# An adaLN block on one core: the first layer norm moved from ScalarE to GpSimd, all 24 turns written out

## The chip, the core and the metric

The kernel runs on one core of a Trainium2 chip. A core has five engines that each work through an instruction stream of their own: TensorE (PE, matmuls and transposes), VectorE (DVE), ScalarE (ACT), GpSimd (POOL) and SyncE (SP, here for transfers only). They are held together by semaphores. The metric is the time of one execution on the device in microseconds.

## The reference

Input x has 16 batches of 256 tokens with 128 features, all in float32. Six vectors per batch (sa, ca, ga, sb, cb, gb) come from a small modulation matmul.

```python
h = _layernorm(x) * (1 + ca) + sa
x = x + ga * attn(h)        # linear attention, 16 heads of 8: relu(q), relu(k), v, silu(u);
                            # out = q (k^T v), normed per head, times u, times Wo
h = _layernorm(x) * (1 + cb) + sb
x = x + gb * ffn(h)         # 8 experts of width 512, the best one per token, gelu, weighted

def _layernorm(x, axis=-1, eps=1e-05):
    m = jnp.mean(x, axis=axis, keepdims=True)
    v = jnp.var(x, axis=axis, keepdims=True)
    return (x - m) / jnp.sqrt(v + eps)
```

## The kernel before, in words

The kernel has two parts. The first runs the attention and the routing for each batch and ends with the tokens scattered, as rows of 386 words, into a table in HBM that is ordered by expert. The second takes 39 tiles of 128 rows from that table through their experts and scatters the results into the output.

The first part is a software pipeline of 24 turns (0 to 23). In turn t, step k is done for batch t - k, if there is such a batch: step 0 takes the statistics of x, step 1 computes 1/sqrt (eight links of a chain on VectorE) and shift = -mean * inv, step 2 applies the first layer norm and projects, steps 3 to 5 are attention and its output projection, step 6 does the statistics of the second norm, step 7 applies it and computes the router's logits, step 8 ranks the tokens, counts their rows and scatters them. Every engine has its own function `turn(t)` with the steps in an order written by hand, and works in that order. `turns()` calls it: turns 0 to 7 written out, turns 8 to 15 as a loop of two laps of four turns, turns 16 to 23 written out. Sixteen batches make steps 2 run in turns 2 to 17.

What the change and the prediction touch:

- **The first layer norm (L578 to L583).** ScalarE computes xn = x * inv + shift for the two halves (128 tokens each) of a batch, one ACTIVATE each, at the top of its turn. It waits for `shift_done` of the turn before (L577). The two halves raise `xn_done`.
- **TensorE (L1089 to L1094).** The first thing of its turn is to wait for `xn_done` and transpose the two halves. hT (ScalarE, L598) scales the transposes, and the projections L1124, L1156 and L1157 use hT.
- **VectorE.** Near the end of its turn it takes the ranks (L861, L864, L869, the last rank product being L1142 on TensorE), then shift (L888), row_no (L895) and gated (L900).
- **GpSimd (L480 to L526).** The order of a turn is: the gains (L486), which wait for the last link of the root; in turn 4 the clearing of the table (L459); in turns 4 to 6 `gate_weights(g)` (L465); three copies into the rows (L502, L510, L511); last the scatter of the two halves of step 8, two indirect transfers (L521), which wait for `row_no_done`. Ahead of turn 0 stands `gate_weights(0)`, which waits for the load gateB, and that for the modulation.

A few lines of the GpSimd function, with its start and the end of a turn:

```python
            pool.wait_ge(wT_done, 2)
            gate_weights(0)
            pool.wait_ge(consts, N_CONST)
...
                    wait_apart(pool, row_no_done, b + 1, pool_passed)
                    for n in range(T):
                        nc.gpsimd.indirect_dma_start(
```

Of the kernel before, what the change touches and what calls it, by code (L numbers as in the profile page):

```python
# [23 lines left out]
ALU = mybir.AluOpType  # L24
# [6 lines left out]
T = SEQ // P  # L31
# [44 lines left out]
class Turn:  # L76

    def __init__(self, first, loop=None):
        self.first, self.loop = first, loop  # L80

    def live(self, step):
        return self.loop is not None or 0 <= self.first - step < BATCHES

    def b(self, step):
        at = self.first - step
        return at if self.loop is None else self.loop * RING + at

    def slot(self, step):
        return (self.first - step) % RING  # L90

    def lap(self, step):
        at = (self.first - step) // RING
        return at if self.loop is None else self.loop + at

def wait_apart(eng, signal, value, passed):
# [3 lines left out]

FILL = STEPS
LAPS = (BATCHES - FILL + RING - 1) // RING

def at(t, turn):

    return t.loop is None and t.first == turn

def turns(eng, body, first=0):

    for i in range(first, FILL):
        body(Turn(i))
    with eng.Fori(0, LAPS) as lap:
        for r in range(RING):
            body(Turn(FILL + r, lap))
    for i in range(FILL + RING * LAPS, BATCHES + STEPS):
        body(Turn(i))  # L120

def adaln_block(nc, x, Wq, Wk, Wv, Wu, Wo, gate_w, w1, b1, w2, b2, c, wmod, out):
# [4 lines left out]
    with ctx:  # L128
# [199 lines left out]
        @block.sync  # L328
        def _(sp):
            def load_x(g):  # L330
                first, end = X_FIRST[g], (X_FIRST + (BATCHES,))[g + 1]
                sp.dma_start(x_sb[:, first:end, :, :].rearrange("p b t d -> p b (t d)"),
                             x_b[first:end].rearrange("b p t d -> p b (t d)")).then_inc(x_loaded[g], 16)

            sp.dma_start(c_in[:, :], c).then_inc(c_loaded, 16)
            sp.dma_start(wmod_sb[:, :], wmod).then_inc(wmod_loaded, 16)
            load_x(0)
            for n, w in enumerate((Wv, Wu, Wo)):
                sp.dma_start(w_in[:, 2 + n, :], w).then_inc(w_loaded, 16)
            for g in range(1, 4):  # L340
                load_x(g)
            sp.dma_start(gate_sb[:, :], gate_w).then_inc(gate_loaded, 16)
            sp.dma_start(b2_in[:, :], b2).then_inc(b2_loaded, 16)
            sp.dma_start(b1_in[:, :], b1.rearrange("e (ch f) -> (e ch) f", ch=CH)).then_inc(b1_loaded, 16)

            sp.wait_ge(mod_done, 2)
            sp.dma_start(mod_dram, mod_rows[:, :, :].rearrange("b j d -> b (j d)")).then_inc(mod_stored, 16)
            sp.wait_ge(mod_stored, 16)
            for g in range(GROUPS):
                sp.dma_start(gateB[:, g * GROUP:(g + 1) * GROUP, :],  # L350
                             mod_dram[g * GROUP:(g + 1) * GROUP, 0:D].partition_broadcast(P)).then_inc(gate_spread[g], 16)
            load_x(4)

            sp.wait_ge(b2_step, 6)
            for n in range(3):
                sp.dma_start(b2_rows[n:n + 1, :].rearrange("o (e f) -> o e f", e=EXPERTS),
                             b2_part[:, n, :]).then_inc(b2_moved, 16)

            def turn(t):
                if at(t, FETCH_TURN):  # L360
                    for s in range(RING):
                        sp.wait_ge(scattered[s], 16 * (T * len(range(s, EARLY_BATCHES, RING)) + 1))
                    sp.wait_ge(plan_done, 1)
                if t.loop is None and t.first >= FETCH_TURN:
                    for j in range((t.first - FETCH_TURN) * FETCHES, min((t.first - FETCH_TURN + 1) * FETCHES, EARLY)):
                        fetch(j, j)
                if t.live(5):
                    sp.wait_ge(x2_done, t.b(5) + 1)
                for g in range(GROUPS):
                    if at(t, GATE2_TURN + g // 2):  # L370
                        sp.dma_start(gate2B[:, g * GROUP:(g + 1) * GROUP, :],
                                     mod_dram[g * GROUP:(g + 1) * GROUP, D:2 * D].partition_broadcast(P)).then_inc(gate2_spread[g], 16)
                if t.live(6):

                    if t.loop is not None:
                        load_expert(t.b(8))
            def fetch(j, s):

                row = sp.value_load(first_i[0:1, bass.ds(j, 1)], min_val=0, max_val=EXPERTS * TOKENS - P)
                sp.dma_start(got[:, s, :].bitcast(U32), table[bass.ds(row, P), :]).then_inc(fetched[s], 16)  # L380

            def load_expert(e):

                sp.dma_start(w1_sb[:, bass.ds(e * FF, FF)], w1[bass.ds(e, 1)].rearrange("o d f -> d (o f)")).then_inc(experts_loaded, 16)
                sp.dma_start(w2_sb[:, bass.ds(e * FF, FF)].rearrange("p (ch d) -> p ch d", ch=CH),
                             w2[bass.ds(e, 1)].rearrange("o (ch f) d -> f (o ch) d", ch=CH)).then_inc(experts_loaded, 16)

            turns(sp, turn)

            for s in range(RING):
                sp.wait_ge(scattered[s], 16 * (T * (BATCHES // RING) + 1))
            sp.wait_ge(plan_done, 2)
            for j in range(EARLY, LOADS):
                fetch(j, j)
            with sp.Fori(1, TILES // LOADS) as lap:
                for s in range(LOADS):
                    sp.wait_ge(res_done, LOADS * (lap - 1) + s + 1)
                    fetch(LOADS * lap + s, s)
            for j in range(TILES // LOADS * LOADS, TILES):  # L400
                sp.wait_ge(res_done, j - LOADS + 1)
                fetch(j, j % LOADS)

        @block.gpsimd
        def _(pool):
# [72 lines left out]
                    in_=res[:, s, :], in_offset=None, bounds_check=TOKENS - 1, oob_is_err=False).then_inc(stored[s], 16)  # L478

            def turn(t):  # L480
                if t.live(4):

                    b, s = t.b(4), t.slot(4)
                    pool.wait_ge(silu_done, b + 1)
                    pool.wait_ge(root_step, ROOT_LINKS * t.b(0))
                    nc.gpsimd.tensor_tensor(  # L486
                        gain[:, s % PAIR, :, :], silu_u[:, s % PAIR, :, :].rearrange("p t (h k) -> p (t h) k", k=HD),
                        inv[:, t.slot(0), HEAD_LO:NRM].unsqueeze(2).to_broadcast([P, T * HEADS, HD]), ALU.mult).then_inc(gain_done, 1)
# [5 lines left out]
                if t.live(7):  # L494
# [8 lines left out]
                                          token_no[:, bass.ds(b, 1), :].rearrange("p o t -> p (o t)")).then_inc(token_put, 1)  # L503
                    if isinstance(b, int) and b == 0:
                        pool.wait_ge(gate2_spread[0], 16)
                    if t.loop is not None and t.first == FILL:
                        for g in range(1, GROUPS):
                            pool.wait_ge(gate2_spread[g], 16)
                    wait_apart(pool, x2_done, b + 1, pool_passed)
# [30 lines left out]
        def _(sc):  # L540
# [32 lines left out]

            def turn(t):
                ip = (t.slot(0) - 1) % RING
                if t.live(2) or t.live(7):
                    sc.wait_ge(shift_done, t.b(1))  # L577
                if t.live(2):  # L578
                    b, s = t.b(2), t.slot(2)
                    for n in range(T):  # L580
                        nc.scalar.activation(xn[:, s % PAIR, n, :], x_sb[:, bass.ds(b, 1), n, :].rearrange("p o d -> p (o d)"), ACT.Identity,  # L581
                                             scale=inv[:, ip, LN1_LO + n:LN1_LO + n + 1],
                                             bias=shift[:, ip, LN1_LO + n:LN1_LO + n + 1]).then_inc(xn_done, 1)  # L583
                if t.live(3):
                    b, s = t.b(3), t.slot(3)
                    sc.wait_ge(kvu_ready, b + 1)
# [19 lines left out]
                if t.live(8):  # L606
                    b, s = t.b(8), t.slot(8)
                    sc.wait_ge(logit_d_done, b + 1)
                    if t.loop is None and t.first >= TILE_TURN:
                        nc.scalar.activation(probs[:, s, :, :], logit_d[:, s, :, :], ACT.Tanh, scale=0.5).then_inc(probs_done, 1)  # L610
                    else:
                        nc.scalar.activation(probs[:, s, :, :], logit_d[:, s, :, :], ACT.Exp).then_inc(probs_done, 1)
                    sc.wait_ge(h2_ready, b + 1)
                    if not (isinstance(b, int) and b < RING):
                        sc.wait_ge(scattered[s], 16 * (T * t.lap(8) + 1))
                    nc.scalar.activation(rows[:, s, :, ROW_H:ROW_H + D], h2_ps.rearrange("p (t d) -> p t d", t=T), ACT.Copy).then_inc(h2_done, 1)
# [43 lines left out]
        def _(dve):  # L660
# [59 lines left out]
            def turn(t):  # L720
                i, ti, tn = t.b(0), t.slot(0), (t.slot(0) + 1) % RING
                rooted = t.live(1) or t.live(4) or t.live(6)
                bits = lambda ap: ap.bitcast(I32)
                by_tanh = t.loop is None and t.first >= TILE_TURN
                exps_before = 3 * (t.first - TILE_TURN)

                def root(link):
# [517 lines left out]
```

## Time and profile before

| | us |
|---|---|
| median of 3 runs | 209.28 (207.9 to 209.51) |
| the profiled execution | 207.92 |
| its span in the trace | 206.1 |
| TensorE, VectorE, ScalarE, GpSimd busy in it | 178.4, 147.6, 141.0, 110.1 |
| turns 8 to 16 (first transposes of 8 to those of 17) | 41.92 to 89.44 |
| the tiles of the second part, first to last | about 104 to 195 |

### The profile page before, as it was taken

What the parts mean: (1) busy time and instruction counts of PE and PEld (TensorE: products, weight loads), DVE (VectorE), ACT (ScalarE), POOL (GpSimd) and SP (SyncE); (2) the same over time, 40 slices, a digit from 0 to 9 for tenths busy, and PEclk for the clock granted to TensorE, in tenths of its full rate; (3) what the DMA queues carried; (4) which work ended last, traced back from release to release, by engine and by line L of the source; (5) the groups of instructions that cost most, each with busy time, mean ns of one, the idle gap of its engine ahead of it and who ended that gap; (6) DMA issues with size and microseconds to landing.
All of it is one profiled execution on the core that took longest, in us unless ns stands there. A gap on an engine that the chain in (4) does not pass through costs nothing.

```text
span 206.1 us, 6293 instructions
## 1 busy us (share of the span) xinstructions
PE 178.4 (87%) x1345; PEld 154.3 (75%) x1346; DVE 147.6 (72%) x813; ACT 141.0 (68%) x461; POOL 110.1 (53%) x172
## 2 busy tenths in 40 slices
PE   1788878899999999999784998999999999999800
PEld 0554546788888788887564998999999999999700
DVE  1785799989999999899996768865556555556310
ACT  2326757899999999998698336766766767667400
POOL 8132483337665666657855556555545445455430
PEclk9999999999999999999998569999999999999965
DMA  5628396205555655523883222277656444201000
GB/s 164 186 64 262 117 273 146 66 8 182 180 175 177 178 178 178 181 78 109 227 252 112 77 77 96 57 204 194 189 162 184 147 123 125 74 17 38 15 0 0
DMA packets 22297, 27.17 MB, mean 132 GB/s; under 512 B 2727, under 2 KB 18737, under 8 KB 22272
## 3 DMA queue, kind: packets, MB, share of 16 engines
q1 hardware_dynamic: 18240, 16.75, 29.9%
q0 software_dynamic: 3744, 10.01, 13.7%
q8 instruction: 9, 0.15, 0.3%
q14 instruction: 16, 0.13, 0.2%
q10 hardware_dynamic: 288, 0.13, 0.2%
HBM read 16.85 MB, written 10.48 MB: 133 GB/s over the span
## 4 chain that ended last, share of the span: by engine, by line
PE 66%; DVE 12%; ACT 6%; issue 5%; SPq 2%; DMA 2%; POOL 2%; ACTq 0%; DVEq 0%; POOLq 0%
PE ps L1072 17%; PE ps L1084 17%; PE ps L1124 5%; PE ps L1157 3%; PE ps L1101 3%; PE ps L1151 2%; PE ps L1115 2%; PE ps L1167 2%; PE ps L1058 2%; PE ps L1156 2%; PE ps L1112 2%; DMA b_in<-in_L_ffn_b_dram 2%; PE ps L1172 2%; PE ps L1129 1%; DVE err L739 1%
## 5 line engine op out<-in xcount | busy, mean ns | idle before, releaser
L563 ACT ACTIVATE actT<-ps,b1T 128x128 f32<-128x128 f32 x156 | 44.6, 368 | 27.7 <-PE ps L1072 26.7
L476 POOL DMA_INDIRECT out_dram<-res,dst_no x39 | 38.7, 993 | 33.4 <-DVE res L978 25.0
L521 POOL DMA_INDIRECT row_table<-rows,row_no x32 | 32.3, 1011 | 21.6 <-POOL rows L511 8.9
L1072 PE MATMUL ps<-tT,w_tile 128*128 128x128 f32 x312 | 43.6, 282 | 0.0
L1084 PE MATMUL ps<-w_sb,actT 128*128 x312 | 43.2, 283 | 0.5 <-ACT actT L563 0.5
L1084 PEld LDWEIGHTS ps<-w_sb,actT 128*128 128x128 f32 x312 | 39.7, 199 | 0.8 <-issue 0.7
L1072 PEld LDWEIGHTS ps<-tT,w_tile 128*128 128x128 f32 x312 | 39.7, 198 | 0.1
L965 DVE COPY w_tile<-w_sb 128x512 f32 x36 | 15.9, 443 | 19.5 <-PE ps L1072 11.2
L486 POOL TENSOR_TENSOR gain<-silu_u,inv 128x256 f32<-128x256 f32 x16 | 10.0, 628 | 23.5 <-DVE inv L751 23.5
L581 ACT ACTIVATE xn<-x_sb,shift,inv 128x128 f32<-128x128 f32 (+1 forms) x32 | 14.0, 489 | 3.2 <-DVE shift L888 3.1
L1124 PE MATMUL ps<-wkvuT,hT 128*128 128x384 f32 x32 | 14.3, 528 | 1.3 <-ACT hT L598 1.2
L1167 PEld LDWEIGHTS ps<-gate_sb,h2T 128*128 128x128 f32 x64 | 10.1, 207 | 5.9 <-issue 2.4
L603 ACT ACTIVATE xn<-x_sb,shift,inv 128x128 f32<-128x128 f32 x32 | 14.3, 514 | 0.0
L1157 PE MATMUL ps<-wkvuT,hT 128*128 128x384 f32 x32 | 13.7, 510 | 0.0
L975 DVE SCALAR_TENSOR_TENSOR scaled<-ps,got 128x128 f32<-128x128 f32 x39 | 13.4, 344 | 0.0
L973 DVE TENSOR_TENSOR dst_no<-got,skip 128x1 uint32<-128x1 f32 x39 | 6.4, 163 | 9.4 <-PE ps L1086 6.9
L556 ACT ACTIVATE tT<-ps 128x128 f32<-128x128 f32 x39 | 11.4, 292 | 2.1 <-PE ps L1058 2.1
L978 DVE TENSOR_TENSOR res<-scaled,got 128x128 f32<-128x128 f32 x39 | 11.4, 292 | 1.3
L1101 PE MATMUL ps<-v_sb,k_sb 128*128 128x128 f32 x64 | 11.3, 299 | 0.7 <-ACT v_sb L588 0.3
L1058 PE MATMUL ps<-ident,got 128*128 128x128 f32 x39 | 11.2, 287 | 0.5 <-ACT tT L556 0.5
L1151 PE MATMUL ps<-kv_sb,qT 128*128 128x128 f32 x64 | 10.8, 291 | 0.7 <-DVE kv_sb L825 0.7
L1167 PE MATMUL ps<-gate_sb,h2T 128*128 128x8 f32 x64 | 9.3, 254 | 2.3 <-DVE ends L869 2.3
(186 smaller groups left out, 431.0 us busy)
## 6 DMA issues: line engine op xcount, KB each, us to landing
got<-row_table SPq DMA_DIRECT2D x39, 193.0 KB, 2.6
w_sb<-in_L_ffn_w_dram SPq DMA_DIRECT2D x16, 256.0 KB
row_table<-got POOLq DMA_DIRECT2D x4, 386.0 KB, 5.6
gateB<-mod_rows SPq DMA_DIRECT2D x4, 256.0 KB, 4.3
x_sb<-in_L_attn_x_dram SPq DMA_DIRECT2D x1, 1024.0 KB, 7.9
gate2B<-mod_rows SPq DMA_DIRECT2D x4, 256.0 KB, 5.1
out_dram<-res,dst_no POOLq DMA_INDIRECT x39
x_sb<-in_L_attn_x_dram SPq DMA_DIRECT2D x1, 512.0 KB, 5.1
```

Of the source, the lines that this page charges most:

```text
L476: nc.gpsimd.indirect_dma_start(out=out_rows, out_offset=bass.IndirectOffsetOnAxis(ap=dst_no[:, s:s + 1], axis=0), in_=res[:, s, :], in_off ...
L521: nc.gpsimd.indirect_dma_start(out=table, out_offset=bass.IndirectOffsetOnAxis(ap=row_no[:, s, n:n + 1], axis=0), in_=rows[:, s, n, :].bit ...
L563: last = nc.scalar.activation(actT[:, s, ch * P:(ch + 1) * P], hid_ps[:, k % PAIR, ch * P:(ch + 1) * P], ACT.Gelu, bias=b1T[:, bass.ds(e * ...
L965: nc.vector.tensor_copy(w1_tile[:, s, :], w1_sb[:, bass.ds(e * FF, FF)]).then_inc(w1_done, 1)
L1058: nc.tensor.transpose(tT_ps, got[:, k, ROW_H:ROW_H + D], ident[:, :]).then_inc(tT_ready, 1)
L1072: last = nc.tensor.matmul(hid_ps[:, k % PAIR, ch * P:(ch + 1) * P], w1_tile[:, s, ch * P:(ch + 1) * P], tT[:, s, :], start=True, stop=True)
L1084: nc.tensor.matmul(y, actT[:, s, ch * P:(ch + 1) * P], w2_sb[:, bass.ds(e * FF + ch * D, D)], start=(ch == 0), stop=False)
L1101: last = nc.tensor.matmul(kv_ps, k_sb[:, s % PAIR, n, :], v_sb[:, s % PAIR, n, :], start=(n == 0), stop=(n == T - 1))
L1124: nc.tensor.matmul(kvu_ps[:, 0, :], hT[:, s % PAIR, 0:P], wkvuT[:, :], start=True, stop=True)
L1151: last = nc.tensor.matmul(att_ps[:, n * D:(n + 1) * D], qT[:, s % PAIR, n * P:(n + 1) * P], kv_sb[:, s % PAIR, :], start=True, stop=True)
L1157: nc.tensor.matmul(kvu_ps[:, 1, :], hT[:, s % PAIR, P:2 * P], wkvuT[:, :], start=True, stop=True).then_inc(kvu_ready, 1)
L1167: last = nc.tensor.matmul(logit_ps[:, n, :], h2T[:, s % PAIR, n * P:(n + 1) * P], gate_sb[:, :], start=True, stop=True)
```

## The change

GpSimd computes xn with a `tensor_scalar` (multiply, add) for each half, at the top of its turn, behind a wait for `shift_done` and, from the third batch on, for the transposes of two batches before (`xnT_ready`). ScalarE's two ACTIVATEs go, and its wait for `shift_done` stays only where step 7 is live. The loop of turns 8 to 15 is replaced by written-out turns; batch numbers and slots become constants, and the conditions on `t.loop` follow from it.

```diff
 def turns(eng, body, first=0):
 
-    for i in range(first, FILL):
-        body(Turn(i))
-    with eng.Fori(0, LAPS) as lap:
-        for r in range(RING):
-            body(Turn(FILL + r, lap))
-    for i in range(FILL + RING * LAPS, BATCHES + STEPS):
+    for i in range(first, BATCHES + STEPS):
         body(Turn(i))
...
-                    if t.loop is not None:
+                    if STEPS <= t.first < STEPS + EXPERTS:
                         load_expert(t.b(8))
...
             def turn(t):
+                if t.live(2):
+
+                    b, s, ip = t.b(2), t.slot(2), (t.slot(0) - 1) % RING
+                    pool.wait_ge(shift_done, t.b(1))
+                    if not (isinstance(b, int) and b < PAIR):
+                        pool.wait_ge(xnT_ready, b - PAIR + 1)
+                    for n in range(T):
+                        nc.gpsimd.tensor_scalar(xn[:, s % PAIR, n, :], x_sb[:, bass.ds(b, 1), n, :].rearrange("p o d -> p (o d)"),
+                                                inv[:, ip, LN1_LO + n:LN1_LO + n + 1], shift[:, ip, LN1_LO + n:LN1_LO + n + 1],
+                                                ALU.mult, ALU.add).then_inc(xn_done, 1)
                 if t.live(4):
...
-                if t.live(2) or t.live(7):
+                if t.live(7):
                     sc.wait_ge(shift_done, t.b(1))
-                if t.live(2):
-                    b, s = t.b(2), t.slot(2)
-                    for n in range(T):
-                        nc.scalar.activation(xn[:, s % PAIR, n, :], x_sb[:, bass.ds(b, 1), n, :].rearrange("p o d -> p (o d)"), ACT.Identity,
-                                             scale=inv[:, ip, LN1_LO + n:LN1_LO + n + 1],
-                                             bias=shift[:, ip, LN1_LO + n:LN1_LO + n + 1]).then_inc(xn_done, 1)
```

## Rows read from the trace of the kernel before

**Rows 1.** Busy time by stretch: stretch, length, each engine's busy us (instructions), granted clock, DMA.
```profile
24.90:31.70 6.80, 4.88 (x26) 3.20 (x27) 6.32 (x22) 4.39 (x15) 5.23 (x6) 1.00 0.87 249
41.90:89.40 47.50, 47.34 (x353) 38.35 (x352) 44.09 (x301) 46.68 (x145) 29.35 (x52) 1.00 0.51 156
108.00:112.00 4.00, 1.79 (x18) 1.36 (x16) 2.89 (x20) 3.44 (x12) 2.87 (x5) 1.00 0.40 136
116.00:120.00 4.00, 4.00 (x24) 3.80 (x23) 2.58 (x16) 1.71 (x5) 1.54 (x5) 0.50 0.14 49
```

**Rows 2.** Timeline of TensorE: start, us, line, operation, [idle before <-releaser].
```profile
10.46 0.68 PE L1093 MATMUL ps<-ident,xn 128*128 128x128 f32 x2
...
20.41 0.44 PE L1093 MATMUL ps<-ident,xn 128*128 128x128 f32 x2 [0.41 <-ACT xn L581]
...
24.85 0.44 PE L1093 MATMUL ps<-ident,xn 128*128 128x128 f32 x2
...
41.92 0.38 PE L1093 MATMUL ps<-ident,xn 128*128 128x128 f32 x2
...
57.59 0.38 PE L1093 MATMUL ps<-ident,xn 128*128 128x128 f32 x2
...
60.41 0.17 PE L1142 MATMUL ps<-onehot,ones 128*128 128x8 bf16 x1
...
62.89 0.38 PE L1093 MATMUL ps<-ident,xn 128*128 128x128 f32 x2
...
89.44 0.38 PE L1093 MATMUL ps<-ident,xn 128*128 128x128 f32 x2
```

**Rows 3.** Timeline of VectorE and ScalarE, end of turn 11 and start of 12.
```profile
61.73 0.14 DVE L895 TENSOR_REDUCE row_no<-place 128x2 uint32<-128x16 f32 x1
...
61.74 0.88 ACT L581 ACTIVATE xn<-x_sb,shift,inv 128x128 f32 x2
```

**Rows 4.** Timeline of GpSimd, turn 11; in brackets the idle time before and its releaser.
```profile
60.49 0.62 POOL L486 TENSOR_TENSOR gain<-silu_u,inv 128x256 f32<-128x256 f32 x1 [0.59 <-DVE inv L751]
...
61.19 0.39 POOL L510 COPY rows<-x_sb 128x256 f32<-128x256 f32 x1
61.53 0.39 POOL L511 COPY rows<-gate2B 128x256 f32 x1
62.79 1.02 POOL L521 DMA_INDIRECT row_table<-rows,row_no  x1 [0.87 <-POOL rows L511]
64.11 1.00 POOL L521 DMA_INDIRECT row_table<-rows,row_no  x1 [0.30 <-issue]
```

**Rows 5.** Timeline of VectorE, GpSimd and TensorE in the drain, turns 17 to 23.
```profile
92.81 0.62 DVE L864 TENSOR_TENSOR place<-place,onehot 128x16 f32<-128x16 f32 x1
...
97.62 0.17 DVE L864 TENSOR_TENSOR place<-place,onehot 128x16 f32<-128x16 f32 x1
...
100.83 0.98 POOL L521 DMA_INDIRECT row_table<-rows,row_no  x1 [0.30 <-issue]
101.84 0.64 POOL L486 TENSOR_TENSOR gain<-silu_u,inv 128x256 f32<-128x256 f32 x1
...
119.89 1.91 PE L1084 MATMUL ps<-w_sb,actT 128*128 x8
...
123.37 1.06 PE L1084 MATMUL ps<-w_sb,actT 128*128 x8
```

**Rows 6.** Timeline of ScalarE, GpSimd and VectorE, start and turn 4.
```profile
9.44 0.88 ACT L581 ACTIVATE xn<-x_sb,shift,inv 128x128 f32<-128x128 f32 x2 [0.67 <-DVE shift L888]
...
16.26 1.26 POOL L465 TENSOR_TENSOR wo_gate<-woT,gateB 128x512 f32<-128x512 f32 x1 [3.90 <-DMA gateB<-mod_rows]
...
23.83 3.16 POOL L459 DMA_DIRECT2D row_table<-got  x4
27.02 1.28 POOL L465 TENSOR_TENSOR wo_gate<-woT,gateB 128x512 f32<-128x512 f32 x1
...
27.23 1.12 DVE L739 TENSOR_TENSOR err<-guess 128x36 f32<-128x36 f32 x1
```

More of the change, by code:

```diff
@@ L76, with __init__ @@
 class Turn:
-    def __init__(self, first, loop=None):
-        self.first, self.loop = first, loop
+    def __init__(self, first):
+        self.first = first
     def live(self, step):
-        return self.loop is not None or 0 <= self.first - step < BATCHES
+        return 0 <= self.first - step < BATCHES
     def b(self, step):
-        at = self.first - step
-        return at if self.loop is None else self.loop * RING + at
+        return self.first - step
     def slot(self, step):
@@ L92, in lap @@
     def lap(self, step):
-        at = (self.first - step) // RING
-        return at if self.loop is None else self.loop + at
+        return (self.first - step) // RING
 def wait_apart(eng, signal, value, passed):
@@ L103 @@
 FILL = STEPS
-LAPS = (BATCHES - FILL + RING - 1) // RING
 def at(t, turn):
-    return t.loop is None and t.first == turn
+    return t.first == turn
 def turns(eng, body, first=0):
-    for i in range(first, FILL):
-        body(Turn(i))
-    with eng.Fori(0, LAPS) as lap:
-        for r in range(RING):
-            body(Turn(FILL + r, lap))
-    for i in range(FILL + RING * LAPS, BATCHES + STEPS):
+    for i in range(first, BATCHES + STEPS):
         body(Turn(i))
@@ L363, in turn @@
                     sp.wait_ge(plan_done, 1)
-                if t.loop is None and t.first >= FETCH_TURN:
+                if t.first >= FETCH_TURN:
                     for j in range((t.first - FETCH_TURN) * FETCHES, min((t.first - FETCH_TURN + 1) * FETCHES, EARLY)):
@@ L505, in turn @@
                         pool.wait_ge(gate2_spread[0], 16)
-                    if t.loop is not None and t.first == FILL:
+                    if at(t, FILL):
                         for g in range(1, GROUPS):
@@ L608, in turn @@
                     sc.wait_ge(logit_d_done, b + 1)
-                    if t.loop is None and t.first >= TILE_TURN:
+                    if t.first >= TILE_TURN:
                         nc.scalar.activation(probs[:, s, :, :], logit_d[:, s, :, :], ACT.Tanh, scale=0.5).then_inc(probs_done, 1)
@@ L723, in turn @@
                 bits = lambda ap: ap.bitcast(I32)
-                by_tanh = t.loop is None and t.first >= TILE_TURN
+                by_tanh = t.first >= TILE_TURN
                 exps_before = 3 * (t.first - TILE_TURN)
```

## The prediction

> **What bounds the kernel now.** The page's busy shares came first, but a share is an average over unlike stages, so I took the busy time by stretch. From 41.90 to 89.40 us, where turns 8 to 16 run, TensorE is busy 47.34 of 47.50 us and ScalarE 46.68, GpSimd 29.35 [rows 1]. TensorE and ScalarE are both full there, and no turn can be shorter than TensorE's share. The reader may think that GpSimd has room. The timeline of turn 11 tells how much of it is usable. I write S for the moment at which TensorE starts a turn, with the two transposes of xn: 57.59 in turn 11, 62.89 in turn 12. TensorE reaches the last rank product 2.82 us after S, at 60.41 [rows 2]. VectorE writes row_no from 61.73 to 61.87. ScalarE applies the layer norm for turn 12 from 61.74 to 62.62 [rows 3], and the transposes of turn 12 follow. GpSimd meanwhile still has the scatter of turn 11 ahead of it: the first transfer starts at 62.79, 0.92 us after row_no, the second at 64.11, and it ends at 65.11 [rows 4]. That is 2.22 us after TensorE has begun the next turn. Today nobody waits for this lateness.
>
> **The change, part by part.** Two instructions per turn leave ScalarE and join GpSimd's queue at the top of its turn, behind the scatter of the turn before. The engine works in order: in the drain the next instruction starts 0.03 us after a scatter has ended (100.83 + 0.98, then 101.84) [rows 5]. Queued behind xn are the gains, row copies and scatters on GpSimd; waiting for xn is the first instruction of TensorE's turn, and so all of that turn.
>
> *Price of one xn.* The trace has no GpSimd operation with one input and two per-partition scalars. Below it stands the copy of 256 elements, 0.34 us from start to start (61.19 to 61.53), so some 0.25 for half the elements with the fixed part. Above it stands the two-input gain of 256 elements, 0.62 [rows 4]. I take 0.40, nearer the copy, since one tensor is read, with something for the scalars. A pair is 0.80, bounds 0.50 to 1.25. Handing it on to TensorE costs 0.14: ScalarE's first pair ends at 9.44 + 0.88 = 10.32 [rows 6], the transposes start at 10.46 [rows 2].
>
> *Start, +8.0 us.* GpSimd's first xn comes behind gate_weights(0), which waits for the gateB load and runs from 16.26 to 17.52 [rows 6]. So S of turn 2 becomes 17.52 + 0.80 + 0.14 = 18.46 instead of 10.46. VectorE can run ahead meanwhile, but cannot give this back, as the projections follow from xn.
>
> *Turn 4, +4.4 us.* GpSimd's queue of turn 4 holds the gain, the four table-clearing transfers (3.16 us) and gate_weights(1), which ends at 27.02 + 1.28 = 28.30 [rows 6], 7.89 after S = 20.41. Then xn and the handing on: 7.89 + 0.94 = 8.83 for a turn that now takes 24.85 - 20.41 = 4.44 [rows 2].
>
> *Turns 5 to 7, -1.0 us.* They take 41.92 - 24.85 = 17.07 now [rows 2], 5.69 each, although they hold fewer steps than turns 8 to 16, which take 5.28. In turn 5 a VectorE instruction on 36 elements took 1.12 us and ended with gate_weights(1) on GpSimd [rows 6]. The new xn of turn 5 waits until that work is over, so such overlap moves ahead of the turn; three turns of about 5.0 give 15.0. I take half of the gain, as the idle time before turn 5 may cost clock (below).
>
> *Turns 8 to 16, +25.9 us at full clock.* Nine times a scatter stands ahead of an xn. One period is: S to the end of row_no, 61.87 - 57.59 = 4.28, less 0.3, an estimate, since ScalarE's work on the projections is then finished before S and TensorE waits for none of it; 0.92 until the scatter; 65.11 - 62.79 = 2.32 for the two transfers; 0.80 for xn; 0.14. The sum is 8.16, times nine 73.4, against 89.44 - 41.92 = 47.5 now [rows 2 to 4].
>
> *TensorE's clock, +7.2 us.* In that period TensorE works some 5.2 us and stands idle for 3 in one piece. The stretch from 108 to 112 us, busy 1.79 of 4 us, is followed by a granted clock of 0.50, the 1.2 GHz level, from 116 to 120; the stretch from 24.90 to 31.70, busy 4.88 of 6.80, kept 1.00, which is 2.4 GHz [rows 1]. The new idle piece alone is longer than all idle time of 108 to 112, so I expect falls. At 1.2 GHz eight matmuls of L1084 take 1.91 us, at 2.4 GHz 1.06 [rows 5]; the 2.82 us from S to the rank product would then grow by up to 2.5. In nine turns that is 0 to 22.5 us; since a slowed TensorE is busier and so should win its clock back, I take a third, 0.8 per turn. By the Trainium skill (TensorE: Matmul & The Clock Gate, "What's actually happening") the slow level is the default and activity releases it; this trace agrees where it went from 1.00 to 0.50 behind 108 to 112 us. By that rule the falls belong in the sum; by the ramp's stretch alone they would not, and the sum would be 7.2 lower.
>
> *What is saved.* ScalarE loses 16 pairs of at most 0.88 us [rows 3], 14.1 us in all; it buys only the 0.3 per turn above, because TensorE was as full. Writing the eight looped turns out removes one jump back. The nine turns with it take 5.28 each and turn 11, without one, 5.30 [rows 2], so there is nothing to win; longer code shows no price either, as turns 16 and 17 are written out already. From turn 17 on nothing changes in kind; I take 0.5 off for a ScalarE that is not behind.
>
> *Sum:* 8.0 + 4.4 - 1.0 + 25.9 + 7.2 - 0.5 = 44.0 on the profiled execution's 207.92 us (span 206.1 and 1.8 around it): 251.9, so 252. The median of the runs shown, 209.28, lies 1.4 above that execution, which the range holds easily.
>
> *A rule that speaks against the change.* In turn 17 a VectorE instruction of 16 elements with two SBUF inputs (L864) takes 0.62 us while the gain runs on GpSimd, and 0.17 in turn 18, before the gain [rows 5]. The Trainium skill (SBUF — State Buffer, "Who interferes with whom") says that a VectorE instruction with two SBUF inputs contends with a GpSimd one that reads SBUF; the trace agrees, at these numbers. In my sum it costs nothing: xn falls where VectorE has done what it can and waits for the next turn's products. If it does cost, it is the third rival.
>
> **The rivals.** *Clock stays full:* 252 - 7.2 = 245. For it: the ramp's idle pieces left the clock alone. Against it: 108 to 112 us. *Clock low throughout turns 8 to 16:* 245 + 22.5 = 267; against it, TensorE would be busy nearly all the time then. *VectorE is held up by xn as well:* a pair's 0.8 more in each of nine turns, 252 + 7.2 = 259. It decides only if VectorE is not yet waiting when xn runs. *GpSimd's transfers let xn pass, and ScalarE sets the pace* (the other side): then no turn waits for a scatter or the clearing, and 14.1 us of ScalarE's work goes; with the 8.0 of the start left, 207.9 + 8.0 - 14.1 = 202. It decides if xn ends by S + 5.1, 3 us sooner than the queue allows. Against it: the 0.03 us of [rows 5], and TensorE's 47.34 of 47.50. If xn passes but TensorE keeps the pace, 207.9 + 8.0 - 0.5 gives 215.
>
> **How the numbers follow.** Clock falling part of the time 0.55 (own range 246 to 262, which takes in xn's bounds: 0.30 less or 0.45 more in a pair, over some twelve turns -3.6 to +5.4); clock full 0.20; low throughout 0.10; VectorE held up too 0.07; passing, but TensorE-bound 0.04; passing and faster 0.02; a change that leaves the time where it was 0.02. The likeliest gives 252. The range, 240 to 267, reaches from the cheap end of the full clock to the low clock; outside it lie the passing cases, the unchanged one and the dear ends. Within 1% is about what a measurement of this kernel cannot tell from no change: faster 0.02, same 0.02, slower 0.96.
>
> **What would show it.** In the changed profile TensorE's L1093 transposes wait for GpSimd's xn in every turn; the first starts near 18.5 us; the period from turn 8 on is 8 to 9.5 us; xn starts right behind the second scatter; ScalarE and TensorE fall well under their full shares there; the granted clock shows 0.5 in parts of these turns. I am wrong if an xn starts before the scatter of the turn before has ended, if a pair takes well over 1.25 us, or if the period is set by something that ends later than xn.

## The result, and the profile after

The changed kernel takes 256.03 us (252.75 to 256.94, 4 runs), the one before 208.64 (207.9 to 209.51, 4 runs): a ratio of 1.225, 95% interval 1.219 to 1.230. The profiled execution of the changed kernel took 256.94 us, with a span of 255.2; all sums below are made in that span, against 206.1 before, so 49.1 us have to be found. That execution counts as slow, being 1.7% above the fastest of its four, and the ratio leaves it out; its granted clock, 0.919, is no lower than that of the others (0.912 to 0.914).

First the starts of TensorE's turns, from its timeline in the changed kernel (L1089 is the old L1093). The bracket is TensorE's idle time ahead of the row and what ended it.

```profile
18.48 0.66 PE L1089 MATMUL ps<-ident,xn 128*128 128x128 f32 x2 [8.44 <-POOL xn L480]
...
29.58 0.38 PE L1089 MATMUL ps<-ident,xn 128*128 128x128 f32 x2
...
38.73 0.44 PE L1089 MATMUL ps<-ident,xn 128*128 128x128 f32 x2 [4.37 <-POOL xn L480]
...
55.21 0.44 PE L1089 MATMUL ps<-ident,xn 128*128 128x128 f32 x2
...
92.69 0.44 PE L1089 MATMUL ps<-ident,xn 128*128 128x128 f32 x2 [2.79 <-POOL xn L480]
...
100.76 0.52 PE L1089 MATMUL ps<-ident,xn 128*128 128x128 f32 x2 [2.86 <-POOL xn L480]
...
110.50 0.44 PE L1089 MATMUL ps<-ident,xn 128*128 128x128 f32 x2 [2.87 <-POOL xn L480]
...
137.69 0.44 PE L1089 MATMUL ps<-ident,xn 128*128 128x128 f32 x2 [2.84 <-POOL xn L480]
```

They answer to [rows 2]. Subtracting from row to row gives the whole loss, term by term:

| stretch | before | after | loss | forecast |
|---|---|---|---|---|
| to the first transposes (turn 2) | 10.46 | 18.48 | 8.0 | 8.0 |
| turns 2 and 3 | 9.95 | 11.10 | 1.2 | 0 |
| turn 4 | 4.44 | 9.15 | 4.7 | 4.4 |
| turns 5 to 7 | 17.07 | 16.48 | -0.6 | -1.0 |
| turns 8 to 16 | 47.52 | 82.48 | 35.0 | 33.1 |
| turn 17 to the end of the span | 116.66 | 117.51 | 0.9 | -0.5 |
| sum | 206.1 | 255.2 | 49.1 | 44.0 |

GpSimd's timeline in turn 12, up to the xn of turn 13, shows why TensorE waits, and answers to [rows 4] and [rows 5].

```profile
95.06 0.63 POOL L488 TENSOR_TENSOR gain<-silu_u,inv 128x256 f32<-128x256 f32 x1 [2.42 <-DVE inv L747]
95.63 0.19 POOL L504 COPY rows<-token_no 128x2 f32<-128x2 f32 x1
95.75 0.40 POOL L512 COPY rows<-x_sb 128x256 f32<-128x256 f32 x1
96.09 0.42 POOL L513 COPY rows<-gate2B 128x256 f32<-128x256 f32 x1
97.45 1.04 POOL L523 DMA_INDIRECT row_table<-rows,row_no  x1 [0.94 <-DVE row_no L891]
98.79 0.99 POOL L523 DMA_INDIRECT row_table<-rows,row_no  x1 [0.30 <-issue]
99.83 0.87 POOL L480 TENSOR_SCALAR xn<-x_sb,inv,shift 128x128 f32<-128x128 f32 x2
```

```profile
96.11 0.14 DVE L884 SCALAR_TENSOR_TENSOR shift<-mean_var,inv 128x4 f32<-128x4 f32 x1
...
96.37 0.15 DVE L891 TENSOR_REDUCE row_no<-place 128x2 uint32<-128x16 f32 x1
```

The reader is to see the order on GpSimd: gains, copies, two transfers of the scatter, and right behind them, 0.05 us after the second has ended (98.79 + 0.99 = 99.78), the xn pair. VectorE (the two rows below GpSimd's) had written shift for it at 96.11 to 96.25, so the operands lay ready for 3.6 us. TensorE's transposes start at 100.76, 0.06 after the pair. The view of waits puts a total on it:

```profile
PE ps L1089 <- POOL xn L480: 39.0, 12, 8.4
...
ACT hT L594 <- PE ps L1089: 38.3, 12, 10.5
```

TensorE waits 39.0 us in 12 waits for GpSimd's xn, and ScalarE, whom the change was to relieve, waits 38.3 for the transposes behind it. The windows (columns as in [rows 1]) show the stretch of turns 8 to 16, then turn 12 of it and turn 13.

```profile
55.21:137.69 82.48, 56.60 (x353) 46.22 (x352) 48.13 (x317) 43.52 (x130) 39.17 (x72) 0.88 0.30 95
92.69:100.76 8.07, 5.21 (x39) 4.33 (x40) 4.76 (x34) 4.68 (x14) 4.36 (x8) 1.00 0.36 115
100.76:110.50 9.74, 6.87 (x39) 5.69 (x39) 5.39 (x34) 4.80 (x14) 4.35 (x8) 0.82 0.31 97
```

No engine is full any more: TensorE 56.60 of 82.48 us, GpSimd 39.17. GpSimd is busy for less than half of the stretch that it sets the pace of. And one turn is 8.07 us long, the next 9.74, with the same instructions; the granted clock is 1.00 in the first and 0.82 on the mean in the second. Rows from TensorE's timeline, two of turn 12 and three of turn 13, show the two levels.

```profile
93.41 0.60 PE L1108 MATMUL ps<-x_sb,ident 128*128 128x256 f32 x2
...
94.29 0.81 PE L1120 MATMUL ps<-wkvuT,hT 128*128 128x384 f32 x2
...
101.93 1.06 PE L1108 MATMUL ps<-x_sb,ident 128*128 128x256 f32 x2
...
103.64 1.19 PE L1120 MATMUL ps<-wkvuT,hT 128*128 128x384 f32 x2
104.66 0.38 PE L1125 MATMUL ps<-ident,xn 128*128 128x128 f32 x2
```

At the start of turn 13 the clock is low, after TensorE has idled 2.86 us (granted 0.50 from 101.8 to 104.3, the 1.2 GHz level), and it comes back late in that turn's first half: the transposes of L1125 at 104.66 take 0.38, as in turn 12. Six of the nine turns are of the long kind (9 to 11 and 13 to 15, 9.38 to 9.76 us); turns 12 and 16 take 8.07 and 8.05, and turn 8, the first with a scatter, 8.56.

### The profile page after: what moved, and what is told of

It reads as the page before. It is cut to its first block, busy times and chain, and to the rows that moved or that the text cites. A ratio compares the mean times of both kernels' runs of the same rounds, so it can differ in the third digit from the quotient of the medians.

```text
span 255.2 us, 5967 instructions
## 1 busy us (share of the span) xinstructions
PE 190.7 (75%) x1345; PEld 164.6 (65%) x1346; DVE 149.2 (58%) x813; ACT 132.5 (52%) x429; POOL 124.5 (49%) x204
## 4 chain that ended last, share of the span: by engine, by line
PE 48%; POOL 13%; DVE 12%; issue 12%; DMA 6%; ACT 4%; SPq 1%; DVEq 1%; POOLq 0%; ACTq 0%
PE ps L1068 10%; PE ps L1080 10%; PE ps L1120 6%; POOL row_table L523 4%; POOL xn L480 4%; PE ps L1111 3%; PE ps L1097 3%; PE ps L1108 3%; PE ps L1089 2%; PE ps L1153 2%; PE ps L1125 2%; POOL wo_gate L457 1%; DMA got<-row_table 1%; PE ps L1054 1%; DMA wmod_sb<-in_L_wmod_dram 1%
## 5 line engine op out<-in xcount | busy, mean ns | idle before, releaser
L1089 PE MATMUL ps<-ident,xn 128*128 128x128 f32 x32 | 7.6, 325 | 39.0 <-POOL xn L480 39.0
L1089 PEld LDWEIGHTS ps<-ident,xn 128*128 128x128 f32 x32 | 3.8, 155 | 43.0 <-POOL xn L480 33.2
L594 ACT ACTIVATE hT<-ps,modT 128x256 f32<-128x256 f32 x16 | 9.1, 571 | 38.3 <-PE ps L1089 38.3
L488 POOL TENSOR_TENSOR gain<-silu_u,inv 128x256 f32<-128x256 f32 x16 | 10.0, 628 | 38.3 <-DVE inv L747 38.3
L1120 PE MATMUL ps<-wkvuT,hT 128*128 128x384 f32 x32 | 19.0, 687 | 1.1 <-ACT hT L594 1.1
L480 POOL TENSOR_SCALAR xn<-x_sb,inv,shift 128x128 f32<-128x128 f32 x32 | 14.6, 463 | 8.2 <-DVE shift L884 7.6
L821 DVE TENSOR_TENSOR kv_sb<-ps,head_mask 128x128 f32<-128x128 f32 x16 | 4.6, 289 | 20.2 <-PE ps L1097 20.2
L1111 PEld LDWEIGHTS ps<-wo_gate,gatedT 128*128 128x128 f32 x64 | 13.2, 260 | 2.9 <-ACT gatedT L590 1.2
L622 ACT ACTIVATE h2T<-ps,modT 128x256 f32<-128x256 f32 x16 | 9.1, 566 | 9.6 <-PE ps L1125 9.6
L1153 PE MATMUL ps<-wkvuT,hT 128*128 128x384 f32 x32 | 14.0, 522 | 0.0
L1111 PE MATMUL ps<-wo_gate,gatedT 128*128 128x128 f32 x64 | 13.5, 350 | 0.4 <-ACT gatedT L590 0.3
L799 DVE SCALAR_TENSOR_TENSOR silu_u<-tanh_u,ps 128x256 f32<-128x256 f32 x16 | 6.7, 418 | 12.1 <-ACT tanh_u L586 12.0
```

What stands on the lines that cost most here:

```text
L480: nc.gpsimd.tensor_scalar(xn[:, s % PAIR, n, :], x_sb[:, bass.ds(b, 1), n, :].rearrange("p o d -> p (o d)"), inv[:, ip, LN1_LO + n:LN1_LO ...
L1089: last = nc.tensor.transpose(xnT_ps[:, n * P:(n + 1) * P], xn[:, s % PAIR, n, :], ident[:, :])
L1111: last = nc.tensor.matmul(proj_ps[:, n * D:(n + 1) * D], gatedT[:, s % PAIR, n * P:(n + 1) * P], wo_gate[:, bass.ds(b, 1), :].rearrange("p ...
L1120: nc.tensor.matmul(kvu_ps[:, 0, :], hT[:, s % PAIR, 0:P], wkvuT[:, :], start=True, stop=True)
L1153: nc.tensor.matmul(kvu_ps[:, 1, :], hT[:, s % PAIR, P:2 * P], wkvuT[:, :], start=True, stop=True).then_inc(kvu_ready, 1)
```

## The experiments

The theory: xn stands in GpSimd's in-order queue behind work that nobody waited for (the table clearing, gate_weights, the scatter), TensorE idles, and the idling costs clock besides. Against it stood: the written-out code costs; GpSimd's work on xn costs as such, by its length or by holding VectorE up; the turns of 9.4 to 9.8 us have another cause than the clock.

**unroll_only.** The layer norm goes back to ScalarE, the turns stay written out.

```diff
             def turn(t):
-                if t.live(2):
...
-                        nc.gpsimd.tensor_scalar(xn[:, s % PAIR, n, :], x_sb[:, bass.ds(b, 1), n, :].rearrange("p o d -> p (o d)"),
...
-                if t.live(7):
+                if t.live(2) or t.live(7):
                     sc.wait_ge(shift_done, t.b(1))
+                if t.live(2):
+                    b, s = t.b(2), t.slot(2)
+                    for n in range(T):
+                        nc.scalar.activation(xn[:, s % PAIR, n, :], x_sb[:, bass.ds(b, 1), n, :].rearrange("p o d -> p (o d)"), ACT.Identity,
```

> All 24 turns written out, the first layer norm back on ScalarE as before. Theory (the wait for xn behind GpSimd's scatter, and the clock): nothing changes, 206.5 to 209.5 us, turns 8 to 16 at 5.2 to 5.3 us each, at full clock. Rival (the longer written-out code costs, by fetching or by its constants): 5 us or more of the 47 lost show here, 213 us and up.

Measured: 208.02 us against 208.0, ratio 0.9992 (0.9967 to 1.0016). Writing the turns out neither costs nor brings anything that shows in the time, and the whole loss belongs to the move. In its profiled execution turns 8 to 16 took 46.81 us (42.02 to 88.83), 0.7 less than the 47.52 of the kernel before.

**shadow.** ScalarE's xn is the one that is used; GpSimd computes it a second time, at the place of the changed kernel, into a tile that nobody reads.

```diff
+        xn_copy = sb("xn_copy", [P, BATCHES, T, D])
...
-                        nc.gpsimd.tensor_scalar(xn[:, s % PAIR, n, :], x_sb[:, bass.ds(b, 1), n, :].rearrange("p o d -> p (o d)"),
+                        nc.gpsimd.tensor_scalar(xn_copy[:, b, n, :], x_sb[:, bass.ds(b, 1), n, :].rearrange("p o d -> p (o d)"),
...
-                                                ALU.mult, ALU.add).then_inc(xn_done, 1)
+                                                ALU.mult, ALU.add)
...
+                if t.live(2):
+                    b, s = t.b(2), t.slot(2)
+                    for n in range(T):
+                        nc.scalar.activation(xn[:, s % PAIR, n, :], x_sb[:, bass.ds(b, 1), n, :].rearrange("p o d -> p (o d)"), ACT.Identity,
```

> ScalarE computes xn and TensorE uses that; GpSimd computes it too, at the place of the changed kernel, into a tile that nobody reads. Theory (TensorE's wait is what costs): first transposes near 10.5 us again, turns 8 to 16 at 5.3 to 5.8 us, since GpSimd has 4.75 us of its own in a turn of 5.28 and gets 0.93 more; 209 to 214 us. Rival (the work on GpSimd itself costs, by occupying it and by holding up VectorE): most of the loss stays, over 235 us.

Measured: 211.81 us, ratio 1.019 (1.015 to 1.023). The same 32 instructions at the same place in the same queue cost 3.8 us when nobody waits for them, and 48 when TensorE does. Most of the 3.8 stands in its turns 8 to 16: their windows, three rows of GpSimd's timeline in turn 12, and four rows of GpSimd, VectorE and TensorE in turn 9, the longest.

```profile
42.20:92.71 50.51, 49.16 (x353) 38.16 (x352) 49.02 (x299) 46.34 (x144) 37.67 (x70) 1.00 0.50 147
```

```profile
66.47 0.98 POOL L524 DMA_INDIRECT row_table<-rows,row_no  x1 [0.31 <-issue]
67.50 0.94 POOL L481 TENSOR_SCALAR xn_copy<-x_sb,inv,shift 128x128 f32<-128x128 f32 x2
68.44 0.64 POOL L489 TENSOR_TENSOR gain<-silu_u,inv 128x256 f32<-128x256 f32 x1
```

```profile
50.02 0.92 POOL L481 TENSOR_SCALAR xn_copy<-x_sb,inv,shift 128x128 f32<-128x128 f32 x2
50.91 0.62 POOL L489 TENSOR_TENSOR gain<-silu_u,inv 128x256 f32<-128x256 f32 x1
...
50.67 1.69 DVE L867 TENSOR_TENSOR place<-place,onehot 128x16 f32<-128x16 f32 x1
...
52.58 0.58 PE L1170 MATMUL ps<-gate_sb,h2T 128*128 128x8 f32 x4 [0.58 <-DVE ends L872]
```

The nine turns take 50.51 us instead of 47.52. The gain starts without idle time behind the extra pair, where it used to wait for VectorE [rows 4]. And VectorE is held up: its busy time is 49.02 us, against 44.09 before [rows 1]. L867, which is L864 of the kernel before, takes 1.69 us in turn 9 and 1.59 in turn 16, while GpSimd runs the pair, the gain and its copies without a pause, and 0.32 and 0.38 in the same turns of the kernel before; in both turns TensorE waits for VectorE's ends behind it. Those two turns, 6.34 and 6.07 us long against 5.20 and 5.19, make 2.0 of the 3.0 us. So the third rival of the prediction does act here, at a small price. What makes up the rest is not shown.

**ahead_of_scatter.** From turn 8 on GpSimd computes the next turn's xn before the turn's own scatter. The body is that of the change, as a function `norm`.

```diff
             def turn(t):
-                if t.live(2):
...
+                if t.live(2) and not Turn(t.first - 1).live(8):
+                    norm(t)
...
+                if t.live(8) and Turn(t.first + 1).live(2):
+                    norm(Turn(t.first + 1))
                 if t.live(8):
```

> As the changed kernel, but from turn 8 on GpSimd computes the next turn's xn ahead of the turn's own scatter instead of behind it. Theory: turns 8 to 16 fall from 9.16 to 5.1 to 5.5 us each at full clock, the late start (18.48) and the long turn 4 (9.15) stay: 256 less some 34 gives 219 to 224 us. Rival (GpSimd is simply too slow for xn, or VectorE is held up by it): over 240 us wherever xn stands.

Measured: 218.79 us, ratio 1.053 (1.049 to 1.058). That is just under the range that I had named. The place in the queue alone is worth 37.2 us, the clock's part of it included. GpSimd's timeline and the windows of turns 8 to 16:

```profile
73.73 0.40 POOL L516 COPY rows<-gate2B 128x256 f32<-128x256 f32 x1
74.11 1.05 POOL L467 TENSOR_SCALAR xn<-x_sb,inv,shift 128x128 f32<-128x128 f32 x2
75.33 1.03 POOL L528 DMA_INDIRECT row_table<-rows,row_no  x1 [0.16 <-issue]
76.67 0.98 POOL L528 DMA_INDIRECT row_table<-rows,row_no  x1 [0.30 <-issue]
77.91 0.63 POOL L491 TENSOR_TENSOR gain<-silu_u,inv 128x256 f32<-128x256 f32 x1 [0.26 <-DVE inv L752]
```

```profile
54.41:101.11 46.70, 46.67 (x353) 38.99 (x352) 43.47 (x300) 41.05 (x127) 38.47 (x70) 1.00 0.54 159
```

The pair is a little slower here, 1.05 us. But the nine turns take 46.70 us, TensorE is full again (46.67), and ScalarE is at 41.05 where it had 46.68 [rows 1]. The gain still waits for VectorE. VectorE's busy time is 43.47 us, where it had 44.09. So VectorE held up by xn, which cost some 2 us in shadow, costs nothing that shows where xn stands ahead of the scatter. The first transposes stay at 18.46.

**warm.** The changed kernel with matmuls into an unused part of a PSUM bank while TensorE would idle.

```diff
+                if t.first == 4 or (t.live(8) and Turn(t.first + 1).live(2)):
+                    for n in range(18 if t.first == 4 else 11):
+                        nc.tensor.matmul(ps[:, 0, SEQ:SEQ + P], ident[:, :], ident[:, :], start=True, stop=True)
```

> As the changed kernel, with 11 matmuls of 128x128 into an unused part of a PSUM bank at the end of TensorE's turns 8 to 16 and 18 in turn 4, so that TensorE hardly idles while it waits for xn. Theory (the turns of 9.4 to 9.8 us are those in which the granted clock fell): granted clock 1.00 from turn 5 on, all nine turns at 8.0 to 8.2 us, 244 to 248 us. Rival (something other than the clock makes two of nine turns 8.05 and seven longer): 254 us or more.

Measured: 243.14 us (242.85 to 245.24), ratio 1.171 (1.166 to 1.177): 12.9 us less than the changed kernel, by giving TensorE more to do. Windows of its turns 8 to 16, and two of its turn starts:

```profile
51.84:125.04 73.20, 69.03 (x551) 61.53 (x550) 46.69 (x317) 42.88 (x130) 39.36 (x72) 1.00 0.33 107
```

```profile
68.48 0.44 PE L1089 MATMUL ps<-ident,xn 128*128 128x128 f32 x2 [0.41 <-POOL xn L480]
76.57 0.44 PE L1089 MATMUL ps<-ident,xn 128*128 128x128 f32 x2 [0.43 <-POOL xn L480]
```

The clock is at 1.00 throughout, the turns take 73.20 / 9 = 8.13 us, and xn is still what TensorE waits for. So of the 35.0 us lost in these turns, 73.20 - 47.52 = 25.7 are the queue and 82.48 - 73.20 = 9.3 the clock. The median came out 0.9 us under the range that I had named. I had counted turns 8 to 16 only: in the profiled execution turns 5 to 7 took 15.06 us instead of 16.48 at a clock of 1.00, turn 17 to the end 116.06 instead of 117.51, and turn 3 was quick (23.39 to 27.66, 4.27 us against 6.14).

**first_ahead.** The xn of turns 2 and 3 go ahead of the b2 copies and of gate_weights(0).

```diff
+            norm(Turn(2))
             pool.wait_ge(b2_loaded, 16)
...
+            norm(Turn(3))
             pool.wait_ge(wT_done, 2)
             gate_weights(0)
...
-                if t.live(2):
+                if t.live(2) and t.first >= 4:
+                    norm(t)
```

> As the changed kernel, but GpSimd computes the xn of turns 2 and 3 ahead of its copies for b2 and of gate_weights(0). Theory: the first transposes come back to 10.4 to 10.8 us, and all that follows comes 7.7 to 8 us sooner: 247 to 249.5 us. Rival (a late start is made good later, as VectorE runs ahead meanwhile): 253 us or more.

Measured: 248.67 us (246.69 to 249.53), ratio 1.193 (1.186 to 1.199): 7.4 us less than the changed kernel. The first transposes start at 10.40. The late start was not made good later.

**twice.** Each xn is computed into a spare tile too, ahead of the one that is used.

```diff
                     for n in range(T):
+                        nc.gpsimd.tensor_scalar(xn_copy[:, b, n, :], x_sb[:, bass.ds(b, 1), n, :].rearrange("p o d -> p (o d)"),
+                                                inv[:, ip, LN1_LO + n:LN1_LO + n + 1], shift[:, ip, LN1_LO + n:LN1_LO + n + 1],
+                                                ALU.mult, ALU.add)
                         nc.gpsimd.tensor_scalar(xn[:, s % PAIR, n, :], x_sb[:, bass.ds(b, 1), n, :].rearrange("p o d -> p (o d)"),
```

> As the changed kernel, with each xn computed a second time into a tile that nobody reads, ahead of the one that is used. Theory (xn stands on the path in turns 2, 4, 5 to 7 in part, and 8 to 16): 0.93 us more in some 11 to 13 of them, 10 to 12 us more than the changed kernel, 265 to 269 us, and a little more if longer idle pieces cost clock. Rival (the pair hides in the wait for the scatter): 258 us or less.

Measured: 270.32 us (268.93 to 271.48), ratio 1.300 (1.294 to 1.307), 14.3 us more than the changed kernel, and over my range. Turns 8 to 16:

```profile
56.59:148.12 91.53, 57.79 (x352) 48.85 (x352) 46.82 (x315) 43.50 (x128) 46.96 (x90) 0.85 0.28 86
```

In the profiled executions the difference is 12.0 us (spans of 267.2 and 255.2), and 9.05 of them are in these turns. The wait ahead of the transposes is 3.73 us in most of them instead of 2.87: the pair stands on the path in full. The 9.05 are not even, though: turns 12 and 16, which kept their clock in the changed kernel, are 2.2 us longer each, the other seven 0.5 to 0.9. Here each of the turns 9 to 16 begins at the low clock (their two transposes take 0.69 us, 0.44 in most of the changed kernel's). I had allowed only a little for the clock.

**all_ahead.** All of it together: the first two xn as in first_ahead, those of turns 5 to 7 ahead of the clearing and gate_weights, those of turns 8 to 17 ahead of the scatter.

```diff
+                if ZERO_TURN <= t.first < ZERO_TURN + GROUPS - 1:
+                    norm(Turn(t.first + 1))
                 if at(t, ZERO_TURN):
                     clear_table()
...
+                if t.first >= ZERO_TURN + GROUPS - 1 and Turn(t.first + 1).live(2):
+                    norm(Turn(t.first + 1))
                 if t.live(8):
```

> GpSimd computes every xn ahead of whatever TensorE does not wait for: those of turns 2 and 3 ahead of gate_weights(0), those of turns 5 to 7 ahead of the table clearing and the other gate_weights, those of turns 8 to 17 ahead of the scatter. Theory (all the loss is the place in GpSimd's queue, and the move itself is nearly free): 206 to 209.5 us, first transposes at 10.5, turn 4 at 4.4 to 4.8 us, turns 8 to 16 at 5.2. Rival (some of the loss belongs to the move itself): 212 us or more.

Measured: 208.03 us against 208.21, ratio 1.0005 (0.9974 to 1.0036). The whole loss is gone with the same instructions on the same engine. It is no faster than the kernel before either, because TensorE fills the turns:

```profile
42.00:89.00 47.00, 46.69 (x353) 38.92 (x353) 43.48 (x303) 41.09 (x126) 38.95 (x72) 1.00 0.52 158
```

ScalarE has 5.6 us less to do in this stretch than in [rows 1], and the turns 8 to 16 (43.12 to 89.64) are 1.0 us shorter in nine. Of that, 0.7 is there in unroll_only as well, with xn on ScalarE, so 0.3 at most is ScalarE's relief, from single executions. Turn 8, though, starts at 43.12 instead of 41.92.

**split.** To keep both the early turns of the kernel before and the shorter turns of all_ahead: ScalarE computes xn up to turn 8, GpSimd from turn 9 on, ahead of the scatter.

```diff
-                if t.live(7):
+                if (t.live(2) and t.first <= 8) or t.live(7):
                     sc.wait_ge(shift_done, t.b(1))
+                if t.live(2) and t.first <= 8:
...
+                if t.live(8) and Turn(t.first + 1).live(2):
+                    norm(Turn(t.first + 1))
```

> ScalarE keeps the xn of turns 2 to 8, where GpSimd has other work that is waited for; GpSimd computes those of turns 9 to 17, ahead of the scatter of the turn before. Theory (TensorE sets turns 8 to 16 at 5.17 us when xn is on time, the ramp is that of the kernel before): turn 8 starts at 41.9 to 42.1, turn 17 at 88.4 to 88.8, and 206 to 207.5 us, some 0.5 to 1 us less than before. Rival (what is won in those turns comes back later, as the drain waits for something else): 207.7 to 209 us, no difference to before.

Measured: 208.28 us against 207.9, ratio 1.0007 (0.9986 to 1.0027): no gain, and my expectation missed. In its profiled execution (209.75 us, the longest of its twelve) turns 8 to 16 took 46.91 us, from 43.30 to 90.21, 0.1 more than in unroll_only. Of the 1.4 us by which turn 8 starts later than in the kernel before, 1.1 are turn 3's, in which ScalarE computes xn as before: it took 6.14 us (15.27 to 21.41) instead of 5.04. What is won in nine turns is less than what turn 3 varies by from trace to trace (4.27 to 6.14 us in the ten).

## Why the prediction was right, and where it was off

The likeliest case came true: the clock falls in part of the turns, and GpSimd's queue sets the pace; 252 was said, 256.03 measured, inside 240 to 267 and inside the case's own range. Of the signs named, two held in part: TensorE waited for GpSimd's xn in 12 of the 16 turns, not in every one, and the turns from 8 on took 8.05 to 9.76 us, where 8 to 9.5 was said.

- **The start, +8.0:** S of turn 2 was put at 18.46 and came at 18.48. first_ahead gives 7.4 of it back.
- **Turn 4, +4.4:** measured 4.7. GpSimd's clearing and gate_weights took what they took before, 3.19 and 1.27 us; its xn pair ran from 37.80 behind them.
- **Turns 5 to 7, -1.0:** measured -0.6. As said, VectorE's long instructions on 36 elements (1.14 and 1.16 us, from 35.02 and 36.73) now lie ahead of turn 5. With the clock kept, in warm, the three turns took 15.06, where 15.0 had been put before the clock; here turn 5 had 0.70 on the mean.
- **The price of an xn:** 0.40 was taken from rows of other operations; the median is 0.448 us, the pair 0.87 to 0.91 and 0.98 from the end of the scatter to TensorE's start, where 0.94 was summed.
- **One period at full clock, 8.16:** measured 8.07 in turn 12 and 8.13 on the mean in warm. Its parts in turn 12: row_no ended 3.83 after S (said 3.98), 0.93 until the scatter (0.92), 2.33 for the transfers (2.32), 0.98 to the next S (0.94).
- **The clock, +7.2:** the falls came as said, and cost 9.3, by warm. The term came near by some luck. Its 2.5 per turn is more than its own rows give, 2.82 * (1.91 / 1.06 - 1) = 2.3, and the six long turns lost 1.3 to 1.7 each against the 8.08 of warm; the third that I took of 22.5 was too little, it is 0.41. In turn 13, 9.74 us long, all that the clock cost lies between S and row_no, as forecast: 106.25 - 100.76 = 5.49 against 3.83.
- **Turns 2 and 3, said to stay as they were:** 1.2 us more in the profiled execution. That step, a term put at nothing, failed: turn 3 took 6.14 us, as it did in split, where nothing of it was changed, but 4.27 in warm, and I had counted one execution's value as fixed. Its matmuls took about the times of the low level (the four of L1097 1.23 us, in warm 0.71), though the windows give the granted clock as 1.00 from 18.48 to 29.58; what makes the turn vary stays open.
- **Turn 17 to the end, -0.5:** measured +0.9, and the sign was wrong. Turn 17 began behind an idle piece of 2.84 us; from 137.69 to 141.30 the granted clock was 0.62 on the mean. I had given the clock's price to turns 8 to 16 only, though the wait ahead of turn 17 also has a turn behind it. In warm, at a clock of 1.00 there, what follows takes 116.06, which is 0.6 less than before.
- **ScalarE's relief brings nothing while TensorE is full:** all_ahead, at 1.0005, shows it with everything else mended.
- **Nothing to win by writing out:** unroll_only, at 0.9992, bears it out for the time. The reading behind it was wrong: turn 11 is the last of the loop's first lap, so the jump back lies at its end. Turns 11 to 13 took 5.30, 5.53 and 5.41 us in the kernel before and 5.18 to 5.19 in unroll_only; whether the jump makes that difference is not shown.
- **VectorE held up, 0.07:** not in the changed kernel's period, which holds no such term (8.07 measured, 8.16 summed without it); shadow shows that it can happen.

By the Trainium skill (GPSIMD Engine Reference, "2.1 Instruction dispatch") all eight cores of GpSimd pop each instruction from one broadcast queue. No run here shows the eight cores; what the runs show is GpSimd's order: in the changed kernel the xn of turn 13 started 0.05 us after the transfers ahead of it had ended, with its operands ready for 3.6 us.

Not tried: what exactly makes the clock fall. It stayed at 1.00 behind the wait of 2.79 us ahead of turn 12 and fell behind that of 2.86 ahead of turn 13; no run changed the idle time alone.

## What to carry to other kernels

Before moving an operation to an engine with idle time, look at where its slot in that engine's in-order queue falls, and not at how idle the engine is: GpSimd was idle for 18 of 47 us, but in turn 11 what stands ahead of xn now ended 2.2 us after the next turn had begun. An operation that another engine's turn begins with goes ahead of all work that nobody is waiting for yet; here that alone took 256 us to 208. And a wait that empties TensorE can have a second price in its clock, here 9.3 us beside 25.7: measure it by filling the wait.

## What was not expected of the hardware

The 0.91 to 0.94 us ahead of a scatter (0.94 <- row_no in the timeline of the changed kernel) are not part of the scatter. In ahead_of_scatter, where row_no is there before GpSimd comes to the scatter, the idle time ahead of the first transfer is 0.16 us. The delay runs from row_no's end, whether GpSimd is waiting or not: in the kernel before, in turn 18, row_no ended at 98.58, a copy ran until 99.28, and the transfer started at 99.51, 0.93 after row_no. Other work put in there, like xn, fills it: in ahead_of_scatter 1.05 of xn and 0.16 stand where 0.94 of waiting stood.

Eleven matmuls per turn that nobody needs made the changed kernel 12.9 us faster (warm).
